# Weights in halves of 512 output columns, keys first, and constants behind the weights

**Trace summary.** How to read it: one execution, slowest core, us unless ns; L and a number is a source line. 1 busy time by engine, 2 the same in 40 slices (tenths; PEclk the granted TensorE clock), 3 DMA queues, 4 the chain that set the end, 5 groups by cost and what they waited for, 6 DMA issues and landing times.

```text
span 3438.6 us, 34049 instructions; the slowest of 8 cores (3427.0 to 3438.6 us)
## 1 busy us (share of the span) xinstructions
PE 1777.6 (52%) x9136; PEld 826.5 (24%) x9136; DVE 2102.5 (61%) x5191; ACT 855.2 (25%) x1423; POOL 1187.8 (35%) x1035
## 2 busy tenths in 40 slices
PE   2646454655546455464555555464554546556323
PEld 1322131322213132221322222132222213222000
DVE  0256657575675757567575666757566675756644
ACT  1223131321413133141312314132231313223000
POOL 0023333333333333333333333333343334333332
PEclk8676676777667676666767766676676767777655
DMA  9179999999999999999999999999999999999999
GB/s 172 46 125 169 172 172 169 171 169 174 170 168 177 168 175 171 174 169 170 174 170 174 169 176 169 169 174 170 172 170 173 172 169 173 169 171 170 172 169 159
DMA packets 155001, 572.96 MB, mean 167 GB/s; under 512 B 17472, under 2 KB 17856, under 8 KB 153920
## 3 DMA queue, kind: packets, MB, share of 16 engines
q0 software_dynamic: 148464, 550.57, 98.2%
q1 hardware_dynamic: 6352, 20.22, 1.7%
HBM read 1112.31 MB, written 8.91 MB: 326 GB/s over the span
## 4 chain that ended last, share of the span: by engine, by line
DMA 53%; PE 17%; issue 13%; DVE 10%; ACT 5%; POOL 1%; DVEq 0%; another core or an unknown queue 0%; ACTq 0%; POOLq 0%; SPq 0%
DMA ring<-expt,fi 51%; PE psA L420 6%; PE psU L605 6%; DVE ring L866 3%; DVE diagb L877 2%; POOL ring L394 1%; DMA xb<-xh 1%; ACT tb L633 1%; PE psT L413 1%; PE psA L523 1%; DMA skd<-expb 1%; PE psT L533 1%; ACT L691 1%; ACT r L702 1%; PE psA L503 1%
## 5 line engine op out<-in xcount | busy, mean ns | idle before, releaser
L394 POOL DMA_INDIRECT ring<-expt,fi x1024 | 1183.7, 1156 | 2231.3 <-PE psU L605 1915.0
L866 DVE SCALAR_TENSOR_TENSOR ring<-ring,xnb 128x1024 bf16<-128x1024 bf16 x1024 | 1247.0, 1224 | 1000.1 <-DMA ring<-expt,fi 998.6
L605 PE MATMUL psU<-ring,diagb 128*128 128x512 bf16 x2048 | 827.5, 517 | 951.1 <-DVE diagb L877 897.3
L605 PEld LDWEIGHTS psU<-ring,diagb 128*128 128x128 bf16 x2048 | 215.7, 121 | 1196.5 <-issue 1146.3
L716 ACT ACTIVATE hg<-hd 128x4 f32<-128x4 f32 (+1 forms) x259 | 53.7, 207 | 1386.3 <-DVE ring L866 1385.2
L877 DVE TENSOR_SCALAR diagb<-ident,hg,wall 128x128 bf16<-128x128 bf16 x1024 | 252.0, 321 | 12.4 <-ACT hg L716 12.4
L420 PE MATMUL psA<-wqkv,tb 128*128 128x512 bf16 x768 | 209.0, 423 | 12.1 <-ACT tb L633 9.9
L691 ACT ACTIVATE expb<-psA,nmax 128x384 bf16<-128x384 f32 x256 | 141.8, 581 | 229.1 <-DVE nmax L777 227.6
L777 DVE TENSOR_REDUCE nmax<-psA 128x1 f32<-128x384 f32 x256 | 137.7, 553 | 97.8 <-PE psA L523 97.8
L503 PE MATMUL psA<-kring,r 64*128 64x384 bf16 x256 | 105.0, 410 | 160.0 <-ACT expb L691 119.8
L716 ACT ACT_TABLE_LOAD x106 | 136.0, 1283 | 159.4 <-DVE ring L866 159.1
(11 more groups left out here) (85 smaller groups left out, 1893.5 us busy)
## 6 DMA issues: line engine op xcount, KB each, us to landing
ring<-expt,fi POOLq DMA_INDIRECT x1024, 14.9
xb<-xh SPq DMA_DIRECT2D x18, 512.0 KB, 9.9
out<-xb SPq DMA_DIRECT2D x15, 512.0 KB, 9.1
wqkv<-wqkvd POOLq DMA_DIRECT2D x3, 2048.0 KB, 32.4
wq<-wqd POOLq DMA_DIRECT2D x2, 2048.0 KB, 82.2
wout<-woutd POOLq DMA_DIRECT2D x1, 2048.0 KB, 58.9
keys<-keysd POOLq DMA_DIRECT2D x1, 1024.0 KB, 78.6
skr<-skd SPq DMA_DIRECT2D x2, 256.0 KB, 4.2
```

Source lines behind the costliest of these rows:

```text
L394: e.indirect_dma_start(out=slot(u), out_offset=None, in_=expt[:, :], in_offset=IndirectOffsetOnAxis(ap=fi32[:, c:c + 1], axis=0),).then_in ...
L605: m = e.matmul(psU[:, 512 * half:512 * (half + 1)], diagb[:, d:d + 128], slot(i)[:, 1024 + 512 * half:1024 + 512 * (half + 1)], start=(s = ...
L866: e.scalar_tensor_tensor(out=dn, in0=dn, scalar=1.0, in1=xnb[:, D * (k % 2):D * (k % 2 + 1)], op0=AO.mult, op1=AO.mult, accum_out=hd[:, c: ...
```

**Timings so far.**

| | before |
|---|---|
| time, median of 3 (range) | 3440.45 us (3440.13 to 3448.68) |
| profiled execution, its own time | 3440.12 us |
| span of the profiled core | 3438.6 us (all cores 3427.0 to 3438.6) |
| busy: TensorE, VectorE, ScalarE, GpSimd | 1777.6, 2102.5, 855.2, 1187.8 us |
| DMA of the core | 572.96 MB, mean 167 GB/s |
| weights' loads, issue to landing | wqkv 32.4 us (median of 3), wout 58.9, wq 82.2 (median of 2), keys 78.6 us |

**Task.**

```python
# attention, x: (4, 4096, 1024), 16 heads of 64
q, k, v = split(layernorm(x) @ w_qkv.T)
content = einsum('bhid,bhjd->bhij', q, k)
qE = einsum('bhld,rd->bhlr', q, rel_emb)
scores = (content + take(qE, clip(j - i, -64, 64) + 64)) / 8
scores = where((j > i) | (i - j >= 256), -inf, scores)
x = x + (softmax(scores) @ v) @ w_out.T
# experts, 8 heads of 8 each per token, out of 65536
xn = rmsnorm(layernorm(x)) * norm_w
q = (xn @ w_q.T).reshape(b, t, 8, 2, 128)
sim1, sim2 = q[..., 0, :] @ keys[:, :, 0], q[..., 1, :] @ keys[:, :, 1]   # 256 keys each
fs, fi = top 8 of the sums of (top 8 of sim1) and (top 8 of sim2)
hidden = gelu(xn . expert_down[fi]) * relu(fs)
x = x + sum(hidden * expert_up[fi])
```

**Modification.** The weights lie in HBM as two halves of 512 columns, each as 4 pieces of 128 rows of 1024 numbers (4 KB), and every half is loaded by its own DMA with its own semaphore; the keys are loaded in two parts in the same way. Keys' weights are loaded first, then those of queries and values. In the plan, the keys of the tiles 2, 0 and 1 are projected first, then the queries of tile 2, then all the values, which before stood between the heads of tile 2. The `shift` constant is loaded once the last weights have landed, ahead of the x tile 3, and no longer right behind `normw`. `wv`, `wout`, `wq` and `keys` have two (or, for `wq`, four) semaphores in place of one each.

```diff
@@ -68,22 +68,28 @@
     def first_steps():
-        a = [("st", 2, 1, None), ("ln1", 2, 0, None), ("tx", 2, 0, "T0"), ("st", 0, 1, None),
-             ("ln1", 0, 0, None), ("q", 2, 0, "A0"), ("q", 2, 1, "A1"), ("tx", 0, 0, "T1"),
-             ("st", 1, 1, None), ("ln1", 1, 0, None), ("qt", 2, 0, "T0"), ("tx", 1, 0, "T1"),
-             ("qe", 2, 0, "A2"), ("qe", 2, 1, "A3"), ("qe", 2, 2, "A0"), ("qe", 2, 3, "A1"),
-             ("skew", 2, 0, None)]
+        a = []
         for j, t in enumerate((2, 0, 1)):
-            a += [("k", t, 0, f"A{(2 * j + 2) % 4}"), ("k", t, 1, f"A{(2 * j + 3) % 4}")]
-        a += [("kt", 2, 0, "T0"), ("kt", 0, 0, "T1"), ("kt", 1, 0, "T0")]
+            a += [("st", t, 1, None), ("ln1", t, 0, None), ("tx", t, 0, f"T{j % 2}")]
+        nb = 0
+        for half in range(2):
+            for t in (2, 0, 1):
+                a.append(("k", t, half, f"A{nb % 4}"))
+                nb += 1
+        a += [("q", 2, 0, "A2"), ("kt", 2, 0, "T1"), ("q", 2, 1, "A3"), ("qt", 2, 0, "T0"),
+              ("qe", 2, 0, "A0"), ("qe", 2, 1, "A1"), ("qe", 2, 2, "A2"), ("qe", 2, 3, "A3"),
+              ("skew", 2, 0, None), ("kt", 0, 0, "T1"), ("kt", 1, 0, "T0")]
+        nb = 0
+        for half in range(2):
+            for t in (2, 0, 1):
+                a.append(("v", t, half, f"A{nb % 4}"))
+                nb += 1
         for kind, t, i, bank in a:
             put(kind, t, i, bank)
     def tile_steps(t):
         a = []
-        late_v = {0: [(2, 0), (2, 1)], 1: [(0, 0)], 2: [(0, 1)], 3: [(1, 0)], 4: [(1, 1)]} if t == 2 else {}
         if t > 2:
             a += [(3, "st", 1, None), (2, "ln1", 0, None), (2, "tx", 0, "T0"),
                   (4, "q", 0, "A0"), (4, "q", 1, "A1"), (4, "k", 0, "A2"), (3, "qt", 0, "T1"),
@@ -94,8 +100,6 @@
                   (2.5, "s2", 3, "A3")]
         for h in range(16):
             a.append((2, "sc", h, f"A{(h + 1) % 3}"))
-            for tv, half in late_v.get(h, []):
-                a.append((4, "v", (tv, half), "A3"))
             if h % 2 == 1:
                 p = h // 2
                 if p >= 1:
@@ -154,10 +158,7 @@
         for wt, kind, i, bank in a:
             while k >= 0 and nu < 64 * k + int(w / total * SPREAD):
                 unit()
-            if kind == "v" and t == 2:
-                put(kind, i[0], i[1], bank)
-            else:
-                put(kind, t, i, bank)
+            put(kind, t, i, bank)
             w += wt
             if t == 2 and nu < EARLY and (nu or (kind == "sel" and i == 1)):
@@ -179,10 +180,8 @@
     xh = nc.dram_tensor("xh", [NT * 128, D], F32, kind="ExternalInput").ap()
-    wqkvd = nc.dram_tensor("wqkvd", [3, 128, 8 * D], F32, kind="ExternalInput").ap()
-    woutd = nc.dram_tensor("woutd", [128, 8 * D], F32, kind="ExternalInput").ap()
-    wqd = nc.dram_tensor("wqd", [2, 128, 8 * D], F32, kind="ExternalInput").ap()
-    keysd = nc.dram_tensor("keysd", [128, 16 * NKEYS], F32, kind="ExternalInput").ap()
+    wd = [nc.dram_tensor(f"wd{i}", [2, 4, 128, 1024], F32, kind="ExternalInput").ap() for i in range(6)]
+    keysd = nc.dram_tensor("keysd", [4, 128, 1024], F32, kind="ExternalInput").ap()
     relTd = nc.dram_tensor("relTd", [128, 65], F32, kind="ExternalInput").ap()
     normwd = nc.dram_tensor("normwd", [128, D], F32, kind="ExternalInput").ap()
     identd = nc.dram_tensor("identd", [128, 3 * 128], BF16, kind="ExternalInput").ap()
@@ -331,13 +330,17 @@
         e.dma_start(out=maskb[:, :], in_=maskd).then_inc(s_mask, 16)
         e.dma_start(out=iota8[:, :], in_=iotad).then_inc(s_iota, 16)
         for st in plan:
-            t = st.t
+            t, n = st.t, st.t - 2
             if st.kind == "x" and t + 1 < NT:
                 if t + 1 >= 5:
                     e.wait_ge(s_ost[(t + 1) % 3], 16 * ((t + 1 - 2) // 3))
                 else:
                     e.wait_ge(s_xln, 3)
+                if n == 0:
+                    e.wait_ge(s_wq[3], 16)
+                    e.dma_start(out=shift[:, :], in_=shiftd).then_inc(s_shift, 16)
                 e.dma_start(out=xtile(t + 1), in_=xh[128 * (t + 1):128 * (t + 2), :]
                             ).then_inc(s_x[(t + 1) % 3], 16)
             elif st.kind == "skew":
@@ -353,7 +356,6 @@
                                 in_=bass.AP(skd.tensor, 64 * half * SKROW, [[SKROW - NH, 64], [1, SKROW]])
                                 ).then_inc(s_skr, 16)
                 e.dma_start(out=normw[:, :], in_=normwd).then_inc(s_normw, 16)
-                e.dma_start(out=shift[:, :], in_=shiftd).then_inc(s_shift, 16)
             elif st.kind == "out":
                 k = st.i
                 if k < NQT - 1:
@@ -373,16 +375,25 @@
     def gps(e):
-        def load(w, src, s):
-            e.dma_start(out=w.rearrange("p (a o) -> p a o", o=2048),
-                        in_=src.rearrange("p (a o) -> p a o", o=2048)).then_inc(s, 16)
-        for i, s in enumerate((s_wqq, s_wk, s_wv)):
-            load(wqkv[i], wqkvd[i], s)
-        load(wout, woutd, s_wout)
-        load(wq[0], wqd[0], s_wq[0])
-        load(keys, keysd, s_keys)
-        load(wq[1], wqd[1], s_wq[1])
+        def load(w, src, half, s):
+            e.dma_start(out=w[:, 4096 * half:4096 * (half + 1)].rearrange("p (a o) -> p a o", o=1024),
+                        in_=src[half].rearrange("a p o -> p a o")).then_inc(s, 16)
+        def load_keys(half):
+            e.dma_start(out=keys[:, 2048 * half:2048 * (half + 1)].rearrange("p (a o) -> p a o", o=1024),
+                        in_=keysd[2 * half:2 * half + 2].rearrange("a p o -> p a o")
+                        ).then_inc(s_keys[half], 16)
+        for w, src, s in ((wqkv[1], wd[1], s_wk), (wqkv[0], wd[0], s_wqq), (wqkv[2], wd[2], s_wv),
+                          (wout, wd[3], s_wout)):
+            for half in range(2):
+                load(w, src, half, s[half])
+        load(wq[0], wd[4], 0, s_wq[0])
+        load_keys(0)
+        load(wq[0], wd[4], 1, s_wq[1])
+        load(wq[1], wd[5], 0, s_wq[2])
+        load_keys(1)
+        load(wq[1], wd[5], 1, s_wq[3])
         for u in range(NU):
             k, s = divmod(u, 64)
             for i, (h0, _) in enumerate(sel_parts(k)):
@@ -414,11 +425,12 @@
                                 in_=src[:, 128 * c:128 * (c + 1)], identity=identb)
             m.then_inc(s_full[st.bank], 1)
-        def project(st, x, w, o):
+        def project(st, x, w, half):
             take(st)
             for c in range(8):
                 m = e.matmul(PS[st.bank][:, :], x[:, 128 * c:128 * (c + 1)],
-                             w[:, 1024 * c + o:1024 * c + o + 512], start=(c == 0), stop=(c == 7))
+                             w[:, 4096 * half + 512 * c:4096 * half + 512 * (c + 1)],
+                             start=(c == 0), stop=(c == 7))
             m.then_inc(s_full[st.bank], 1)
         e.wait_ge(s_ident, 16)
@@ -432,17 +444,17 @@
                 if i == 0:
                     free_after("tx", t, 0)
                 if n == 0:
-                    e.wait_ge(s_wqq, 16)
-                project(st, tb_x(t), wqkv[0], 512 * i)
+                    e.wait_ge(s_wqq[i], 16)
+                project(st, tb_x(t), wqkv[0], i)
             elif kind == "k":
                 if t <= 2:
-                    e.wait_ge(s_wk, 16)
+                    e.wait_ge(s_wk[i], 16)
                     free_after("tx", t, 0)
-                project(st, tb_x(t), wqkv[1], 512 * i)
+                project(st, tb_x(t), wqkv[1], i)
             elif kind == "v":
                 if t <= 2:
-                    e.wait_ge(s_wv, 16)
-                project(st, tb_x(t), wqkv[2], 512 * i)
+                    e.wait_ge(s_wv[i], 16)
+                project(st, tb_x(t), wqkv[2], i)
             elif kind == "qt":
                 free_after("q", t, 0)
                 free_after("q", t, 1)
@@ -562,9 +574,9 @@
             elif kind == "o":
                 if i == 0:
                     free_after("at", t, 0)
-                    if n == 0:
-                        e.wait_ge(s_wout, 16)
-                project(st, tb, wout, 512 * i)
+                if n == 0:
+                    e.wait_ge(s_wout[i], 16)
+                project(st, tb, wout, i)
             elif kind == "tn":
                 e.wait_ge(s_xn, n + 1)
                 transposes(st, xnb[:, D * (n % 2):D * (n % 2 + 1)])
@@ -572,8 +584,8 @@
                 if i == 0:
                     free_after("tn", t, 0)
                 if n == 0:
-                    e.wait_ge(s_wq[i // 2], 16)
-                project(st, tb, wq[i // 2], 512 * (i % 2))
+                    e.wait_ge(s_wq[i], 16)
+                project(st, tb, wq[i // 2], i % 2)
             elif kind == "ft":
                 free_after("fq", t, i)
                 take(st)
@@ -585,8 +597,8 @@
             elif kind == "sim":
                 if i % 2 == 0:
                     free_after("ft", t, i // 2)
-                if i == 0 and n == 0:
-                    e.wait_ge(s_keys, 16)
```

(37 more changed lines are left out.)

**Predicted.** The prediction took the path up to the first gather as the bound: heads 26 us earlier plus 14 us of values moved, 40 us less a few for contention, giving 3403 us, 8 times in 10 between 3388 and 3429 us.

**Outcome.** The kernel now needs 1.2% less time.

The changed kernel takes 3405.28 us (median of 4 runs, 3398.78 to 3410.08), the kernel before beside it 3444.56 us (4 runs, 3440.13 to 3451.97): a ratio of 0.9883, 95% interval 0.9856 to 0.9909, or 39 us less. The profiled span went from 3438.6 us to 3397.2 us. The forecast time was 3403 us.

A forecast was written before the change was run, and what follows sets the result against it.

The forecast's parts named there:

- the stage: From 450 us on, gathers of expert rows fill the DMA engines (share 1.03), so the end moves with the first gather.
- the queue waits for turns, not for bandwidth: Transfers ahead of the heads: each takes 14 to 15 us whatever its size, by turns shared with the weights' 8 KB rows.
- The forecast's rival: Queues share by bytes: heads still start at 101 us, only the values' 14 us are saved, 3426 us; no separate chance given.
- Its way to a slower kernel: Half-size weight rows cost as much as whole ones: weights load until about 185 us, time about 3450 us; slower 0.03.
- the size of the packets: Weight loads: rows of 8 KB halved, transfers 8 to 9 us each instead of 14 to 15, third x tile near 30 us.
- 14 us from moving the values: Heads' stretch before the first gather: the values' matmuls, about 14 us in all, leave it and run while the skew travels.
- The sum: Up to the first gather: 26 us from earlier heads plus 14 us from the values, 40 us, less a few for contention.
- the part that the order plays: Ahead of the heads: after faster x tiles, keys then queries; skew write issued near 55 us instead of 62.5.
- 26 us: Start of the heads: near 75 us instead of 101 us, with skew write and read 8 to 10 us each.

**Why the prediction came near, and what it had wrong.**

**The main cause.** The weights' packets became eight times smaller. In each DMA engine the queue of SyncE, which carries the x tiles, the constants and the skew buffer, gets one row through for each packet of weights. While x tiles loaded, the two queues sent 100 and 100 packets with weight packets of 16 KB in SBUF, as before the change, 256 and 258 with 8 KB, 253 and 255 with 2 KB. An x tile took 14.0, 8.35 and 3.6 us. With nothing but 2 KB packets put into the kernel before, the time fell by 43.8 us (ratio 0.9872, interval 0.9856 to 0.9889). With the new order of steps and loads but the old 16 KB packets it fell by only 6.1 us. The whole change gave 39.3 and, on another chip, 41.9 us.

**Right: the stage.** The forecast said that gathers fill the DMA engines from 450 us on, so that the end moves with the first gather. The DMA share stayed at 1.03, the first gather of the profiled core came 43.6 us earlier, and its span shrank by 41.4 us.

**Right in kind: the queue waits for turns, not for bandwidth.** The forecast read this from transfers of 252 and 160 KB that took 14 to 15 us alike. By the Trainium skill, "DMA: Bandwidth & Descriptors", section "Queues, rings and completion order", each DMA engine takes its queues in turn and changes at the end of a packet. The traces agree on the turns by the counts and the three steps above, and a turn was a single row here. The forecast's rival, that the queues share by bytes, would have left the x tiles at 14 us. Its way to a slower kernel, each small row of weights at the price of a large one with the last weights near 185 us, did not come either: they had landed at about 101 us, and TensorE waited for no weights after 38.4 us.

**Wrong: the size of the packets, the step that failed.** The forecast took the weights' rows for 8 KB before and half of it after, and expected 8 to 9 us for a transfer, the third x tile near 30 us, the skew buffer's write issued near 55 us and the heads near 75 us. The rows in HBM were 32 KB before and 4 KB after: 1007 packets for 13.63 MB before, 6537 for 12.96 MB after. So the third x tile was used at 15.6 us, the write was issued at 47.5 us, and the heads started at 64.9 us. The changed kernel with packets of 8 KB in SBUF, half of those before, shows what halving would have brought: heads at 84 us, and 23.0 us of gain. So even for halved packets the forecast of the heads was too early by 9 us: the x tiles came as forecast (8.35 us each, the third at 32 us), but the write to HBM and the read back took 13.5 and 12.9 us on the profiled core, and not 8 to 10 each.

**Wrong: 14 us from moving the values.** The sum took the values' matmuls off the heads' stretch at their full 14 us. From the heads to the first gather the cores' median went from 66.8 to 59.9 us, 7 us less. The values' matmuls had also brought TensorE to 2.4 GHz for the heads behind them (granted clock 1.00 from 122 to 137 us on the profiled core of the kernel before). With the values put back between the heads of the changed kernel, the clock was 1.00 behind them again and the stretch took 66.6 us. In the changed kernel TensorE waits 5 us for the skew buffer ahead of the heads, and all 16 heads run at 0.50, 1.2 GHz, while the profile has it busy in 13.00 of 13.00 us. Two heads follow each other in 3.58 us there and in 2.52 us at 1.00. The loads beside them are not the reason: with the new order but the old packets the heads ran after the weights had landed, at 0.50 too, and the stretch took 59.8 us. With small packets put into the kernel before and the values ahead of its heads, six of eight cores kept the high clock through much of the heads, and the stretch took 52.4 to 53.1 us there, 14 us less than 66.8. So the 14 us were right where the clock stayed up, and the clock took half of them back.

**Wrong: the part that the order plays.** The forecast put the earlier heads down to rows and order together. Putting the keys first costs: TensorE projects keys from 20.0 us on, then waits 3.7 us, to 38.4 us, for the queries' weights, whose halves are now loaded third and fourth. With small packets in the old order it projects the queries from 27.3 us on, ahead of the keys. The skew buffer's write goes out at 47.5 us instead of 39.6 us, and the heads start at 64.9 instead of 57.7 us (profiled cores). That loses what the values bring. Small packets alone gave 0.9872 (0.9856 to 0.9889) and the whole change gave 0.9876 (0.9859 to 0.9892): no difference that these runs can tell.

**Why 3403 us came so near.** That was luck, as two errors cancelled: the heads came 36 us earlier instead of 26 us, and the values brought 7 us instead of 14 us. The sum of both is 43 us at the first gather (42 by the cores' medians) where 40 us were forecast.

**Open.** Separate waits for the halves and the late load of the `shift` constant were not tried alone. Together with the new order and the moved values they come to nothing that these runs can tell from small packets alone, but what each gives or costs by itself isn't shown. How the 8 us by which the skew buffer's write goes out later divide between the order of the loads and that of the steps wasn't tried either. Why two of eight cores lost the high clock within heads that six cores ran at 2.4 GHz, isn't settled.

**What to carry to other kernels.**

When a small transfer on one queue takes as long as a large one beside a bulk load on another queue, count the packets of the bulk load (MB over packets): each row of the small one pays for one of them, so try shorter rows in the bulk load before reordering anything. Check in the profile how long the rows really are, since adjacent ones are joined whatever the access pattern in the code says. When matmuls are moved out of a latency-bound stretch, read the granted clock of what stays: here half of the expected 14 us went there.

**What the runs showed of the hardware beyond that.**

Rows an eighth as long cost the bulk load nothing that shows here. The last part of `wq` had landed at about 101 us, when `shift` was issued, against 95 us before, but by 95 us the other queue had moved 3.44 MB in the changed kernel and 2.40 MB before, and both queues together 16.40 and 16.03 MB. TensorE's granted clock stayed at 0.50 through 28 us of heads in which the profile has it 97% busy (13.00 and 14.29 us of 13 and 15 us). On the profiled core of the kernel before it was 1.00 through 15 us of the heads, of which it was busy for 14.29 as well. The Trainium skill, "TensorE: Matmul & The Clock Gate", section "Part 1: The HAM clock gate (the "warmup" mystery)", has two levels of this clock, 1.2 and 2.4 GHz; the matmuls of 512 columns in these traces show both, with 8 of them in 3.4 and in 1.73 us.
